# Attention scores as twelve 32-row fp32r products in four banks

## The diff under test

The spread keys shrink to the heads of one 32-row quadrant: row p of `kblk` holds, in four (or two) groups of 77 columns, the key feature p under its own head and zeros elsewhere. Keys and scaled queries are split into an fp32r upper half and the rest. A tile's scores are then, for each of four quadrants in a bank of its own, three products over 32 rows: upper x upper, upper x lower, lower x upper. As four banks now hold scores, the turned probabilities move up one bank, bank 6 holds the last blocks and the values, and bank 7 is shared with the layer norm and the router of the feed-forward part, with new waits. DVE's additions, maxima and subtractions become one instruction over four banks; ACT copies two banks of turned probabilities at once in the first attention, of which DVE copied one before. The second half of the queries goes ahead of the copies of tile 1.

```diff
     def score_banks(heads):
-        return [(n, 6 * n, min(6, heads - 6 * n)) for n in range(-(-heads // 6))]
+        return [(n, n * (heads // 4), heads // 4) for n in range(4)]
...
-    def scores_first(t):
+    def scores(t):
...
-        score_products(t, 0)
-    def score_products(t, *banks):
-        for b in banks:
-            n, h, m = score_banks(heads)[b]
-            ins = mm(ps[:, n, 0:m * S2], tok(qs, t), kblk[:, t // TPC, h * S2:(h + m) * S2], start=True, stop=True)
...
-    def scores_rest(t):
-        score_products(t, *range(1, len(score_banks(heads))))
+        for r, (q, k) in enumerate(((xnh, kblkh), (xnh, kblkl), (xnl, kblkh))):
+            for n, _, m in score_banks(heads):
+                lo, hi = n * QUAD, (n + 1) * QUAD
+                ins = mm(ps[:, n, 0:m * S2], tok(q, t)[lo:hi], k[lo:hi, t // TPC, 0:m * S2], start=(r == 0), stop=(r == 2))
+        ins.then_inc(s["score"], 1)
...
     for t in range(NT + 1):
...
             turn(t)
         if t + 2 < NT:
-            scores_first(t + 2)
+            scores(t + 2)
         if t >= 1:
             back(t - 1)
         if t < NT:
             turn_rest(t)
-        if t + 2 < NT:
-            scores_rest(t + 2)
         if i == 0 and t >= 1:
             project(t - 1)
         if t < NT:
             values(t)
+        if TPC + 1 <= t <= TPC + 3:
+            pe.wait_ge(s["added"], t)
...
# ACT, the copy of the turned probabilities
-    nc.scalar.activation(probT[:, t % 2, 0:4, :]..., bank(3), ACT.Copy)
+    n = min(n_blocks(heads) // 4, 2)
+    nc.scalar.activation(probT[:, t % 2, 0:4 * n, :]..., ps[:, 4:4 + n, :]..., ACT.Copy)
...
# DVE
     def spread_keys(b):
-        v_.tensor_tensor(by_head(kblk[:, b, :], heads), ... [P, heads, S2] ..., ALU.mult)
+        own(v_.tensor_tensor(by_head(kblk[:, b, :], heads // 4), ... [P, heads // 4, S2] ..., ALU.mult))
+        own(v_.tensor_copy(kblkh[:, b, 0:n], kblk[:, b, 0:n]))
+        v_.tensor_tensor(kblkl[:, b, 0:n], kblk[:, b, 0:n], f32(kblkh[:, b, 0:n]), ALU.subtract)
...
     def queries(c):
-        v_.tensor_scalar(qs[:, c, :], bank(6), w(group, "bq"), scale, ALU.add, ALU.mult).then_inc(s["qs"], 1)
+        own(v_.tensor_scalar(qs[:, c, :], bank(6 + c), w(group, "bq"), scale, ALU.add, ALU.mult))
+        own(v_.tensor_copy(xnh[:, c, :], qs[:, c, :]))
+        v_.tensor_tensor(xnl[:, c, :], qs[:, c, :], f32(xnh[:, c, :]), ALU.subtract).then_inc(s["qs"], 1)
...
     def turned(t):
         if nb > 8:
-            v_.tensor_copy(probT[:, t % 2, 4:8, :]..., bank(4))
-            v_.tensor_copy(probT[:, t % 2, 8, :], ps[:, 5, 0:P])
+            v_.tensor_copy(probT[:, t % 2, 8, :], ps[:, 6, 0:P])
...
     for t in range(NT + 1):
+        if t == 1:
+            queries(1)
         if t < NT:
             turned(t)
-        if t == 1:
-            queries(1)
```

More of the change, by code:

```diff
@@ L37 @@
 H0, H1, H2 = 16, 8, 16
+QUAD = 32
 D2 = P // H2
@@ L44 @@
 GRU_ITERS = 3
-ARENA, CONTEXT = 10800, 5760
+ARENA, CONTEXT = 10800, 3908
 ORDER = [(0, 1)] * 5 + [(1, 0)] + [(0, 1)] * 2
@@ L64 @@
 PACK = {
-    "base": layout(("ident", P), ("center", P), ("mean", P), ("ones", P), ("hm16", H0), ("hm8", H1), ("ctx", B * S2)),
+    "base": layout(("ident", P), ("center", P), ("mean", P), ("ones", P), ("hm16", H0 // 4), ("hm8", H1 // 4), ("ctx", B * S2)),
     "a0": layout(("wq", P), ("wk", P), ("wv", P), ("wo", P), ("bq", 1), ("bk", 1), ("bo", 1), ("bias", TPC * S2)),
@@ L140, in program @@
         vs = part([S2, B, P], "context")
-        kblk = part([P, B, H0 * S2], "context")
+        kblk = part([P, B, H0 // 4 * S2], "context")
         vblk = part([P, n_blocks(H0), B, P + H0], "context")
@@ L229, in program @@
         hidh, hidl = (sb(n, [P, 3, CH], F32R) for n in ("hidh", "hidl"))
+        kblkh, kblkl = (sb(n, [P, B, H0 // 4 * S2], F32R) for n in ("kblkh", "kblkl"))
         gates2 = sb("gates2", [P, NT, 2 * E3], F32R)
@@ L276, in ln_bank, with logit_bank @@
         def ln_bank(i, c):
+            if (i, c) in ((1, 0), (3, 0)):
+                return 7
             return 2 if (i, c) == (7, 0) else 6 + c
+        def logit_bank(i, c):
+            return 7 if i < 2 else 6 + c
         def selector(name, n, rows):
@@ L359, in score_banks, with all_scores @@
         def score_banks(heads):
-            return [(n, 6 * n, min(6, heads - 6 * n)) for n in range(-(-heads // 6))]
+            return [(n, n * (heads // 4), heads // 4) for n in range(4)]
+        def all_scores(heads):
+            return ps[:, 0:4, 0:heads // 4 * S2].rearrange("p n (h k) -> p n h k", k=S2)
         def by_head(ap, heads):
@@ L524, in queries @@
                     pe.wait_ge(xn_ready, nth(2 * i, c))
-                    if c == 1:
-                        pe.wait_ge(s["qs"], 1)
-                    mm(bank(6), w(group, "wq"), xn[:, c, :], start=True, stop=True).then_inc(s["q"], 1)
-                def scores_first(t):
+                    mm(bank(6 + c), w(group, "wq"), xn[:, c, :], start=True, stop=True).then_inc(s["q"], 1)
+                def scores(t):
                     if t == 0:
@@ L541, in scores_first @@
                         pe.wait_ge(s["max"] if i == 0 else s["sub"], t)
-                    score_products(t, 0)
-                def score_products(t, *banks):
-                    for b in banks:
-                        n, h, m = score_banks(heads)[b]
-                        ins = mm(ps[:, n, 0:m * S2], tok(qs, t), kblk[:, t // TPC, h * S2:(h + m) * S2], start=True, stop=True)
-                    if b == len(score_banks(heads)) - 1:
-                        ins.then_inc(s["score"], 1)
-                def scores_rest(t):
-                    score_products(t, *range(1, len(score_banks(heads))))
+                    for r, (q, k) in enumerate(((xnh, kblkh), (xnh, kblkl), (xnl, kblkh))):
[3 more added lines that the diff above has]
+                    ins.then_inc(s["score"], 1)
                 def turn(t):
@@ L565, in blocks @@
                         rows = min(P, heads * S2 - j * P)
-                        ins = tr(ps[0:rows, 3 + j // 4, (j % 4) * P:(j % 4 + 1) * P], score[:, t % 3, j * P:j * P + rows], ident)
+                        ins = tr(ps[0:rows, 4 + j // 4, (j % 4) * P:(j % 4 + 1) * P], score[:, t % 3, j * P:j * P + rows], ident)
                     if end == nb:
@@ L579, in values @@
                         rows = min(P, heads * S2 - j * P)
-                        ins = mm(ps[:, 5, SUMS:SUMS + P + heads], probT[0:rows, t % 2, j, :], vblk[0:rows, j, t // TPC, 0:P + heads],
+                        ins = mm(ps[:, 6, SUMS:SUMS + P + heads], probT[0:rows, t % 2, j, :], vblk[0:rows, j, t // TPC, 0:P + heads],
                                  start=(j == 0), stop=(j == nb - 1))
@@ L586, in back @@
                     pe.wait_ge(s["on"], t + 1)
+                    if t == 0:
+                        pe.wait_ge(s["qs"], 2)
                     if t >= 1:
                         pe.wait_ge(s["added"], t)
+                    if t == TPC + 1:
+                        pe.wait_ge(ln_sq, nth(FFN_LN[i], 0))
+                    if t == TPC + 2:
+                        pe.wait_ge(ln_rstd, nth(FFN_LN[i], 0))
+                    if t == TPC + 3:
+                        pe.wait_ge(F["exp_in"], by_chunk(i, 0))
                     tr(ps[:, 7, 0:P], o_tok[:, t % 2, :], ident).then_inc(s["ot"], 1)
@@ L609, in attention @@
                     spread(j)
-                scores_first(0)
-                scores_rest(0)
+                scores(0)
                 if i == 1:
                     center(2, 1)
-                scores_first(1)
-                scores_rest(1)
+                scores(1)
                 if i == 1:
@@ L657, in logits @@
                 for q, t in enumerate(tiles_of(c)):
-                    ins = mm(ps[:, 6 + c, q * E:(q + 1) * E], tok(xn, t), ROUTER[i], start=True, stop=True)
+                    ins = mm(ps[:, logit_bank(i, c), q * E:(q + 1) * E], tok(xn, t), ROUTER[i], start=True, stop=True)
                 ins.then_inc(F["logit"], 1)
@@ L1021, in turned @@
                         act.wait_ge(s["o"], t - 1)
-                    nc.scalar.activation(probT[:, t % 2, 0:4, :].rearrange("p a b -> p (a b)"), bank(3), ACT.Copy).then_inc(s["pt_act"], 1)
+                    n = min(n_blocks(heads) // 4, 2)
+                    nc.scalar.activation(probT[:, t % 2, 0:4 * n, :].rearrange("p a b -> p (a b)"), ps[:, 4:4 + n, :].rearrange("p a b -> p (a b)"),
+                                         ACT.Copy).then_inc(s["pt_act"], 1)
                 def back(t):
@@ L1286, in spread_keys @@
                 def spread_keys(b):
-                    v_.tensor_tensor(by_head(kblk[:, b, :], heads), kT[:, b:b + 1, :].broadcast_to([P, heads, S2]),
-                                         hm.unsqueeze(2).broadcast_to([P, heads, S2]), ALU.mult).then_inc(s["kblk"], 1)
+                    n = heads // 4 * S2
```

(29 more changed lines are left out.)

## The program it belongs to

```python
q = (query @ w_q.T + b_q).reshape(B, T, H, D)     # B=2, T=512, H=16, D=8
k = (key @ w_k.T + b_k).reshape(B, S, H, D)       # S=77
v = (value @ w_v.T + b_v).reshape(B, S, H, D)
scores = jnp.einsum('bthd,bshd->bhts', q * SCALING, k)
scores = scores + attn_bias[None]
scores = jnp.where(key_padding_mask[:, None, None, :], NEG_INF, scores)
attn = jax.nn.softmax(scores, axis=-1)
out = jnp.einsum('bhts,bshd->bthd', attn, v).reshape(B, T, E)
return out @ out_proj_w.T + out_proj_b
```

## The kernel as it stood

| | before |
|---|---|
| time, median of 2 runs (range) | 588.36 us (582.11 to 594.61) |
| time of the profiled execution | 594.55 us |
| its span, mean granted PE clock | 592.3 us, 0.905 |
| PE busy, weight loads | 506.0 us (85%), 324.4 us (55%) |
| DVE, ACT, POOL busy | 398.4 us (67%), 276.5 us (47%), 154.4 us (26%) |
| chain that ended last | PE 61%, DVE 16%, ACT 10%, issue 7% |

### One profiled run, no edit

How to read it: one execution, slowest core, us unless ns; L and a number is a source line. 1 busy time by engine, 2 the same in 40 slices (tenths; PEclk the granted TensorE clock), 3 DMA queues, 4 the chain that set the end, 5 groups by cost and what they waited for, 6 DMA issues and landing times.

```text
span 592.3 us, 6251 instructions
## 1 busy us (share of the span) xinstructions
PE 506.0 (85%) x1886; PEld 324.4 (55%) x1886; DVE 398.4 (67%) x850; ACT 276.5 (47%) x464; POOL 154.4 (26%) x154
## 2 busy tenths in 40 slices
PE   5788987979888977999497999999987788767997
PEld 2456864656454745657274677777732233235663
DVE  1578745788886755762746988888753654556876
ACT  4012235646643344454005455555545866745443
POOL 1466630166796300060000007702720000000000
PEclk9889998978879987996869999999978988968999
DMA  8411000000005200020000002300100000000000
GB/s 315 147 41 53 28 14 1 1 1 0 0 2 189 61 1 1 0 69 11 1 1 0 0 2 67 86 9 5 37 2 0 0 0 1 1 1 0 1 18 18
DMA packets 9826, 17.51 MB, mean 30 GB/s; under 512 B 1217, under 2 KB 8641, under 8 KB 9538
## 3 DMA queue, kind: packets, MB, share of 16 engines
q1 hardware_dynamic: 9794, 17.13, 8.9%
HBM read 16.60 MB, written 0.52 MB: 29 GB/s over the span
## 4 chain that ended last, share of the span: by engine, by line
PE 61%; DVE 16%; ACT 10%; issue 7%; POOL 3%; DMA 1%; SPq 0%; DVEq 0%; POOLq 0%; PEldq 0%
PE ps L646 10%; PE ps L650 10%; PE ps L647 9%; PE ps L547 5%; PE ps L580 4%; POOL xT L451 3%; PE ps L709 2%; PE ps L489 2%; PE ps L494 2%; PE ps L870 2%; DMA w_heads<-in_heads 1%; DVE arena L1548 1%; PE ps L917 1%; ACT arena L1193 1%; ACT arena L1194 1%
## 5 line engine op out<-in xcount | busy, mean ns | idle before, releaser
L646 PE MATMUL ps<-xnh,wh 128*128 128x512 f32 x196 | 88.0, 449 | 10.4 <-DVE arena L1539 6.6
L1090 ACT ACTIVATE hidh<-arena 128x512 fp32r<-128x512 f32 x82 | 51.8, 631 | 77.3 <-DVE arena L1548 75.9
L650 PE MATMUL ps<-xnl,wh 128*128 128x512 f32 x196 | 80.4, 410 | 0.0
L647 PE MATMUL ps<-xnh,wl 128*128 128x512 f32 x196 | 80.3, 410 | 0.0
L417 POOL CAST wh<-stage 128x384 fp32r<-128x384 f32 x49 | 25.7, 525 | 189.1 <-PE ps L650 179.2
L1548 DVE TENSOR_TENSOR arena<-ps,arena 128x512 f32<-128x512 f32 x72 | 49.4, 687 | 25.5 <-PE ps L709 25.5
L1507 DVE TENSOR_TENSOR hidl<-arena,hidh 128x512 fp32r<-128x512 f32 x82 | 58.8, 718 | 6.9 <-ACT hidh L1090 2.2
L419 POOL TENSOR_TENSOR wl<-stage,wh 128x384 fp32r<-128x384 f32 x49 | 59.0, 1205 | 3.9
L646 PEld LDWEIGHTS ps<-xnh,wh 128*128 128x128 f32 x196 | 39.0, 199 | 26.7 <-issue 18.8
L646 PE MATMUL ps<-hidh,wh 128*128 128x512 f32 x98 | 45.2, 461 | 6.8 <-DVE arena L1577 4.2
L1083 ACT ACTIVATE arena<-ps 128x512 f32<-128x512 f32 x64 | 38.0, 598 | 22.3 <-PE ps L650 21.5
(11 more groups left out here) (247 smaller groups left out, 920.4 us busy)
## 6 DMA issues: line engine op xcount, KB each, us to landing
stage<-in_units SPq DMA_DIRECT2D x56, 192.0 KB, 2.4
w_heads<-in_heads SPq DMA_DIRECT2D x1, 1676.0 KB, 8.8
w_heads<-in_dft SPq DMA_DIRECT2D x1, 1280.0 KB, 5.7
w_a<-in_a SPq DMA_DIRECT2D x1, 580.0 KB, 9.0
xT<-in_x SPq DMA_DIRECT2D x1, 512.0 KB, 3.7
out<-xT SPq DMA_DIRECT2D x2, 256.0 KB, 2.0
w_a<-in_a SPq DMA_DIRECT2D x1, 411.5 KB, 5.3
w_base<-in_base SPq DMA_DIRECT2D x1, 345.0 KB, 4.1
```

What stands on the lines that cost most here:

```text
L646: mm(o, unit_part(wh, u, n), hi, start=start, stop=False)
L647: mm(o, unit_part(wl, u, n), hi, start=False, stop=False)
L650: return mm(o, unit_part(wh, u, n), lo, start=False, stop=stop)
L1090: nc.scalar.activation(hidh[:, m % 3, :], hid[:, m % 3, :], ACT.Copy).then_inc(s["hh"], 1)
```

## Timing with the edit

New time over old: 1.0159, so slower.

| | before | after |
|---|---|---|
| time, median (range), runs | 589.69 us (581.12 to 594.61), 10 | 596.41 us (592.71 to 601.07), 11 |
| ratio after to before, 95% interval | | 1.0159 (1.0105 to 1.0214) |
| profiled execution: time, span, mean PE clock | 594.55 us, 592.3 us, 0.905 | 595.75 us, 593.7 us, 0.894 |
| chain that ended last | PE 61%, DVE 16%, ACT 10% | PE 58%, DVE 18%, ACT 11% |

The account below looks back on a forecast made before the run. The prediction took the tensor engine to set the pace in the first attention, with vector engine slack. It summed 588.4 + 0 (first attention) + 4 (splitting) - 3 (second attention) = 589 us, 576 to 607 in 8 of 10 cases.

Parts of the forecast that it names:

- quadrants that take turns: Both attentions: quadrant products do not overlap, 2.96 us per first-attention tile, giving 614 us and slower; overlap was held likelier.
- The score products become cheaper if the quadrants overlap: First attention: three rounds of side-by-side quadrants take 0.74 us in place of 2.08, saving 1.34 us for each tile.
- The 0.25 us put for one product: Score products: a 308-column fp32r product takes about 0.25 us, scaled from 410 ns for 512 columns.
- The copy that they used to cover lies open: First attention: merged ScalarE copy, about 1.1 us, and turned-output copy, 0.27 us, lose their cover; 1.4 us eats the saving.
- The term of 0 for all eight tiles: First attention: score saving and open copies cancel, so the sum for eight tiles is about 0.
- The second attention gains about 3 us: Second attention: half the score columns, copy stays covered; at most 8 x 0.67 us saved, perhaps 3 us on the path.
- The splitting costs four times 1.4 us, of which 4 us lie on the path: Both attentions: each half of the queries needs a rounding and a subtraction, about 0.68 us each; 4 us on the path.

## Looking back

### Why the range held and the sum did not

The forecast was no change, 589 us, in a range of 576 to 607 us. The kernel took 596.4 us, in the range but clearly slower: the ratio is 1.0159 (1.0105 to 1.0214). That the range held is luck: the one way named for a slower kernel, quadrants that take turns, did not come true, and the time rose by another.

**The main cause** is the splitting of queries and keys into upper and lower fp32r parts on VectorE. Without it, with float32 products over the same quadrants and every wait and copy of the change kept, the kernel took 586.6 us, ratio 1.0041 (1.0009 to 1.0073). With the splitting instructions put back and their results read by nobody it took 599.3 us, ratio 1.0232 (1.0143 to 1.0320). In the traces the two attentions go from 130.9 to 148.0 us by it; in the kernel before, whose traces come from the upper end of its times, they took 137.0, in the changed one 144.9. The splitting is not all of the loss: 0.4% stays without it.

- *The score products become cheaper if the quadrants overlap, 0.74 us in place of 2.08.* Right: twelve products take about 0.7 us. The 0.25 us put for one product was too long: 308-column rounds start 0.14 to 0.15 us apart at the full clock. The 410 ns of a 512-column product include what overlaps with the next, as such products start 0.23 us apart.
- *The copy that they used to cover lies open, about 1.4 us, so a tile of the first attention gains nothing.* Right for tiles that still have scores to save: 1.28 us idle, and a step of 6.20 us against 6.22. With the copy shared between ScalarE and VectorE again the step came to 5.94 us, but the stage did not get shorter. The term of 0 for all eight tiles missed the last two, where nothing is saved (last point).
- *The second attention gains about 3 us.* The mechanism was right: its undisturbed step fell from 3.34 us (197.05 to 200.39) to 2.67 us (206.91 to 209.58), and without splitting the stage is 3.4 us shorter than in the traces of before. With it the stage is 4.9 us longer.
- *The splitting costs four times 1.4 us, of which 4 us lie on the path.* This is the step that failed, by its size. First, the sum had only the queries; the keys are split as well, and on VectorE the keys' casts and subtractions are busy 6.4 us over both attentions beside 6.2 us for the queries. With the second half of the queries split alone the kernel took 589.2 us, and measured alongside, with the keys and the first half split as well, 599.3 us. Second, one cast took 2.25 us in place of 0.50. Third, TensorE worked on at the lower clock behind the waits for VectorE: the value products of the second tile take 4.3 us in place of 2.6. Together the splitting is worth 1.2% or 7 us by the ratios of the changed kernel and the one without it, and 14 us in the attention stages of their traces, against 4 us in the sum. In the trace without splitting the first products of the third layer's attention, which the change doesn't touch, took 16.5 us in place of 11.6, so the two spans lie only 8.8 us apart.
- *The waits on the shared bank were in no term.* They show, as 0.39, 0.57 and 0.90 us of idle time in the last tiles of the first attention, with the splitting and without it. Together with the open copy they make the end of that attention 16.57 us long in place of 14.39, in both kernels, at a clock of 0.99 to 1.00. That fits the 0.4% that stays without the splitting, but no run took these waits out, so it is not shown.

### What to carry to other kernels

Splitting a factor for a faster product format is a chain of serial passes on another engine; count all factors, not only the one that the diff shows last, and look at what stands behind them in that engine's order. A product that becomes shorter uncovers the copies that it hid: read in the timeline what lies between two dependent products before the saving is booked. Here four float32 products, one for each quadrant, took 0.8 us without any splitting, near the 0.7 us of the twelve; but even so the kernel was not faster than before.

### What the runs showed of the hardware

A cast of VectorE can wait for GpSimd. Timelines of the changed kernel, DVE and then POOL:

```profile
36.86 2.25 DVE L1302 CAST kblkh<-context 128x308 fp32r<-128x308 f32 x1
```

```profile
36.52 2.42 POOL L442 TENSOR_TENSOR arena<-arena 128x1232 f32<-128x1232 f32 x1 [0.50 <-DVE arena L1327]
```

The cast begins 0.34 us after GpSimd's subtraction and ends 0.17 us after it (39.11 and 38.94); the same cast at 14.82 us, when GpSimd worked on short casts of about 0.5 us each, took 0.50 us. The pair of 2.25 and 2.42 us stands in all four traces in which the keys are split. The Trainium skill (SBUF — State Buffer, Who interferes with whom) says that a cast of VectorE can contend with GpSimd for one pair of ports, and that who comes second is blocked for the whole instruction; this trace agrees, with 2.25 against 0.50 us.

TensorE's clock fell behind such waits, though not behind every one. In all five kernels that split something in tile 1 of the first attention, the value products behind the wait took 3.88 to 4.29 us; in the three traces without splitting there (two of before, one of the changed kernel without it) they took 2.62 us. In the second attention they took 2.56 to 2.61 us against 1.32 to 1.43. The granted clock of the changed kernel shows it, in stretches of tile 1 before its value products, of these products, and of tile 2 (columns as in the table of stretches above):

```profile
39.51:44.42 4.91, 2.51 (x27) 1.86 (x25) 4.11 (x9) 1.57 (x3) 1.11 (x1) 1.00 0.16 40
44.42:48.55 4.13, 4.13 (x23) 4.13 (x22) 1.96 (x3) 0.74 (x1) 2.32 (x2) 0.59 0.00 0
48.55:54.75 6.20, 4.92 (x48) 4.31 (x46) 4.51 (x8) 2.31 (x3) 3.53 (x5) 1.00 0.22 63
```

PE was busy 2.51 of 4.91 us, and the products behind ran at 0.59, that is mostly at 1.2 of 2.4 GHz; in tile 2, with 4.92 of 6.20 us, the clock held. Tile 1 before the change had PE busy 6.17 of 6.18 us at 1.00. The wait alone does not settle it: with the second half of the queries split alone, the value products of tile 6 took 4.29 us at 0.59 behind a stretch with PE busy 1.89 of 3.56 us; in the changed kernel they took 2.62 us at 1.00 behind the same stretch, busy 1.88 of 3.55 us.
